# Scatters of the last chunks block by block, and first chunks in another order, in a two-layer expert kernel

### What does this kernel compute?

```python
def ffn(x):                       # x after a layernorm
    xn = rmsnorm(x) * norm_weight
    probs = softmax(xn @ router_w.T + router_b)
    gates, idx = top_k(probs.T, T // e)          # 2048 rows per expert
    xe = xn[idx]
    hmid = gelu(einsum('ech,efh->ecf', xe, fc1_w) + fc1_b)
    ye = einsum('ecf,ehf->ech', hmid, fc2_w) + fc2_b
    out = zeros.at[idx].add(ye * gates)
    return out / max(zeros.at[idx].add(gates), 1e-9)
x = x + 0.5 * ffn(layernorm(x))
x = x + causal_attention(layernorm(x))
x = x + 0.5 * ffn(layernorm(x))
```

### What does the change do?

In the last three chunks each scatter waits for its own block instead of for a whole chunk (before: the last two, and chunk 28 was scattered together with chunk 29). The gate weights of the last two chunks are gathered together, after the scatters of chunk 28 and before those of chunk 29. The steps at which one more block is scattered move from 11, 13, 15, ... to 11, 14, 16, .... In the first layer's second chunk the rows' halves are written block by block. The fourth list of the first expert and the statistics of chunk 2 come before a part of the choice, the gates and the second expert's tiles one block later, the halves of the first weights one block later; the row factors of the next chunk come behind the first low half of a chunk.

```diff
--- before.py
+++ after.py
@@ -338,6 +338,7 @@
             return slice(lo * TG, hi * TG)
 
         LATE = 9
+        CAUGHT = (11, 14, 16, 18, 20, 22, 24, 26)
 
         def scaled(m, t):
 
@@ -354,7 +355,7 @@
 
         def scattered(m):
 
-            return 0 if m < 4 else 4 * (m - 3) + min(max((m - 9) // 2, 0), 8)
+            return 0 if m < 4 else 4 * (m - 3) + sum(m >= step for step in CAUGHT)
 
         def scaled_rows(n):
 
@@ -612,8 +613,8 @@
                     E, c = divmod(n, NC)
                     for t in range(t0, t1):
                         k = TG * c + t
-                        if t == 0 or n >= N0 + LAST - 2:
-                            pool.wait_ge(s_ys, TG * (n + 1) if n < N0 + LAST - 2 else TG * n + t + 1)
+                        if t == 0 or n >= N0 + LAST - 3:
+                            pool.wait_ge(s_ys, TG * (n + 1) if n < N0 + LAST - 3 else TG * n + t + 1)
                             pool.sem_inc(s_passed[0], 1)
                         pool.indirect_dma_start(acc, bass.IndirectOffsetOnAxis(ap=tok[:, E % 3, k:k + 1].bitcast(U32), axis=0),
                                                 scaled_rows(n)[:, t, :], None, compute_op=ALU.add).then_inc(s_sc[n % YS_RING], 16)
@@ -662,12 +663,12 @@
                     if m + 2 < LAST:
                         gather(N0 + m + 2)
                         scatter_blocks(scattered(m - 1), scattered(m))
-                    if m < LAST:
+                    if m == LAST - 2:
+                        scatter(N0 + m - 2)
+                        weights(weighted(m - 1), TG * LAST)
+                    elif m < LAST - 2:
                         weights(weighted(m - 1), weighted(m))
-                    if m + 2 < LAST:
                         roots(N0 + m + 2)
-                    if m == LAST - 2:
-                        scatter_blocks(scattered(m - 1), TG * m)
                     if layer == 0 and m == LAST - 2:
                         first_factors(0)
                     if layer == 0 and m == LAST - 1:
@@ -680,7 +681,7 @@
                         row_low(1)
                         first_factors(2)
                         scatter(m - 1, 2, TG)
-                    elif m >= LAST - 1:
+                    elif m >= LAST - 2:
                         scatter(N0 + m - 1)
 
             def row_low(z):
@@ -1279,7 +1280,12 @@
                         for t in range(t0, t1):
                             dve.wait_ge(s_xsh, TG * n + t + 1)
                             steps.done(dve.tensor_scalar(xe[:, n % 2, t, :], xe[:, n % 2, t, :], zsx[:, n % 2, t:t + 1], zbx[:, n % 2, t:t + 1], ALU.mult, ALU.add))
+                            if n == 1:
+                                steps.sync()
+                                dve.tensor_tensor(xs[:, t, 1, :], xe[:, n % 2, t, :], xs[:, t, 0, :], ALU.subtract).then_inc(s_xsl, 1)
                         steps.sync()
+                    if layer == 0 and n == 1:
+                        return
                     for t in range(t0, t1):
                         dve.wait_ge(s_xsh, TG * n + t + 1)
                         dve.tensor_tensor(xs[:, t, 1, :], xe[:, n % 2, t, :], xs[:, t, 0, :], ALU.subtract).then_inc(s_xsl, 1)
@@ -1317,10 +1323,10 @@
                     if (m, t) == (0, 1):
                         choice_2(layer)
                     if (m, t) == (0, 3):
+                        rows_stats(E0 * NC + 2)
+                        count_slots(0, E0, 3)
                         choice_3(layer)
                         choice_4(layer)
-                    if (m, t) == (1, 0):
-                        count_slots(0, E0, 3)
                     if (m, t) == (1, 1):
                         choice_5(layer)
                         choice_6(layer)
@@ -1332,7 +1338,7 @@
                         tiles(1, E0 + 1, 0, 1)
                         rows_shift(E0 * NC + 3)
                         gate_sums(layer)
-                    if (m, t) == (2, 0):
+                    if (m, t) == (2, 1):
                         tiles(1, E0 + 1, 1, NC)
                     if m >= 2 and t % 2 == 1 and (m, t) != (2, 1):
                         count_slots(1, E0 + 1, 2 * (m - 2) + t // 2)
@@ -1368,30 +1374,31 @@
                     more = ahead < E0 + NE
                     if more and c == 0 and m > 0:
                         tiles(ahead - E0, ahead, 0, 1)
-                    if m not in (0, 2) and m + 1 < LAST:
-                        rows_shift(n + 1)
                     for t in range(TG):
                         if m < LAST:
                             hidden_lo(n, 2 * t)
+                            if t == 0 and m not in (0, 2) and m + 1 < LAST:
+                                rows_shift(n + 1)
                             hidden_lo(n, 2 * t + 1)
                         if m >= 1:
                             y_bias(n - 1, t)
                         if (m, t) == (2, 0):
+                            count_slots(1, E0 + 1, 0)
+                        if (m, t) == (2, 1):
                             gates(layer)
-                            count_slots(1, E0 + 1, 0)
                         if t == 0 and m + 1 < LAST:
                             rows_lo(n + 1)
                         if m < NC:
                             first_turns(m, t)
-                        if t == (3 if m < NC else 2) and m + 2 < LAST and m != 1:
+                        if t == (3 if m < NC else 2) and m + 2 < LAST and m > 1:
                             rows_stats(n + 2)
                         if more:
                             if m >= NC and (c, t) == (0, 0):
                                 tiles(ahead - E0, ahead, 1, NC)
                             if m >= NC and c < 2 and t % 2 == 1:
                                 count_slots(ahead - E0, ahead, 2 * c + t // 2)
-                            if c == 2 and t < 2:
-                                w1_lo(ahead, t)
+                            if c == 2 and t in (1, 2):
+                                w1_lo(ahead, t - 1)
                             if c == 2 and t == 3:
                                 b2_rows(ahead)
                             if c == 3:
```

### Where does the old version spend its time?

The page is one execution under the profiler, slowest core; times in us unless marked ns, Lnnn a source line. Parts: engine busy times, 40 slices in busy tenths (PEclk is TensorE's granted clock), DMA queues, the critical chain, the costliest instruction groups (busy, mean ns, idle before and its releaser), DMA issues.

```text
span 2059.3 us, 42658 instructions
## 1 busy us (share of the span) xinstructions
PE 1955.1 (95%) x15442; PEld 1358.3 (66%) x15442; DVE 1448.4 (70%) x4307; ACT 1399.0 (68%) x2680; POOL 1264.6 (61%) x1428
## 2 busy tenths in 40 slices
PE   8868999999999998799999999869999999999997
PEld 6635666666666665577777777536666666666665
DVE  7788877677777763489989998778655656556542
ACT  8645676666766764578888787556667666666663
POOL 8232788888888784544444443024887777766755
PEclk9979999999999999899999999989999999999999
DMA  9943555555657453556555554224565555655433
GB/s 288 336 143 100 101 101 98 119 98 106 107 94 129 73 81 62 103 121 162 160 159 145 155 149 113 96 72 116 101 121 101 101 102 95 130 93 100 74 60 42
DMA packets 361746, 242.34 MB, mean 118 GB/s; under 512 B 228929, under 2 KB 348993, under 8 KB 361281
## 3 DMA queue, kind: packets, MB, share of 16 engines
q1 hardware_dynamic: 304192, 172.34, 32.7%
q0 software_dynamic: 57344, 67.29, 21.6%
HBM read 121.03 MB, written 84.93 MB: 100 GB/s over the span
## 4 chain that ended last, share of the span: by engine, by line
PE 81%; DVE 5%; issue 5%; ACT 4%; POOL 2%; DMA 2%; SPq 1%; DVEq 0%; POOLq 0%; ACTq 0%
PE ps L1513 25%; PE ps L1514 25%; PE ps L1515 25%; ACT zt_l L734 2%; PE ps L1739 2%; ACT zt_h L734 1%; PE ps L1613 1%; PE ps L1686 1%; DVE bst L1015 1%; POOL xe L596 1%; PE ps L1768 1%; DMA xa<-x_d 0%; POOL out L618 0%; PE ps L1694 0%; PE ps L1731 0%
## 5 line engine op out<-in xcount | busy, mean ns | idle before, releaser
L1289 DVE SCALAR_TENSOR_TENSOR hid_l<-hf,hid_h 128x512 f16<-128x512 f32 x512 | 348.6, 691 | 310.2 <-ACT hid_h L734 308.9
L1513 PE MATMUL ps<-w_h,hid_h 128*128 128x256 f16 x2048 | 558.8, 273 | 3.9 <-DVE hid_l L1289 3.9
L1514 PE MATMUL ps<-w_l,hid_h 128*128 128x256 f16 x2048 | 558.8, 273 | 0.0
L1515 PE MATMUL ps<-w_h,hid_l 128*128 128x256 f16 x2048 | 558.8, 273 | 0.0
L834 ACT ACTIVATE hf<-ps,b 128x512 f32<-128x512 f32 x512 | 346.4, 677 | 137.8 <-PE ps L1515 105.8
L1513 PE MATMUL ps<-xt,w_h 128*128 128x512 f16 x1024 | 388.6, 380 | 13.5 <-ACT hf L834 9.1
L1515 PE MATMUL ps<-xt,w_l 128*128 128x512 f16 x1024 | 388.6, 379 | 0.0
L1514 PE MATMUL ps<-xt,w_h 128*128 128x512 f16 x1024 | 388.6, 379 | 0.0
L734 ACT ACTIVATE hid_h<-hf 128x512 f16<-128x512 f32 x512 | 322.4, 630 | 16.4
L608 POOL DMA_INDIRECT weight<-gate_d,gate_at x256 | 268.3, 1048 | 78.1 <-issue 74.4
L1513 PEld LDWEIGHTS ps<-w_h,hid_h 128*128 128x128 f16 x2048 | 200.7, 98 | 54.7 <-DVE hid_l L1289 4.7
(11 more groups left out here) (295 smaller groups left out, 4146.6 us busy)
## 6 DMA issues: line engine op xcount, KB each, us to landing
w_st<-fc_t SPq DMA_DIRECT2D x32, 1024.0 KB, 5.9
xin<-x SPq DMA_DIRECT2D x32, 512.0 KB, 6.0
xa<-x_d SPq DMA_DIRECT2D x32, 512.0 KB, 4.6
out<-x SPq DMA_DIRECT2D x32, 512.0 KB, 5.3
z_d<-z SPq DMA_DIRECT2D x32, 512.0 KB, 6.1
xt<-xs SPq DMA_TRANSPOSE x256
weight<-gate_d,gate_at POOLq DMA_INDIRECT x256
b_st<-fc_b SPq DMA_DIRECT2D x16, 128.0 KB
```

What stands on the lines that cost most here:

```text
L1289: dve.scalar_tensor_tensor(hid_l[:, n % 2, f, :], hf[:, f % HF, :], HS, hid_h[:, n % 2, f, :], ALU.mult, ALU.subtract).then_inc(s_hl, 1)
L1513: pe.matmul(dst, lh, rh, start=first, stop=False)
L1514: pe.matmul(dst, lh, rl, start=False, stop=False)
L1515: return pe.matmul(dst, ll, rh, start=False, stop=last)
```

### What were the times without the change?

| | |
|---|---|
| time, median of 3 runs | 2059.93 us (2059.39 to 2060.3) |
| the profiled execution's own time | 2061.12 us |
| its span | 2059.3 us |
| TensorE matmul (PE) busy | 1955.1 us (95%) |
| VectorE (DVE) busy | 1448.4 us (70%) |
| ScalarE (ACT) busy | 1399.0 us (68%) |
| GpSimd (POOL) busy | 1264.6 us (61%) |
| TensorE's share of the chain that ended last | 81% |

### What was predicted before the run?

TensorE is busy nearly the whole span, so only its idle places can give time back: 11.6 + 3.4 + 4 = 19 us, predicting 2041 us with a range of 2035 to 2048.

### Faster or slower?

The edit saved 0.79% of the run time.

The changed kernel takes 2043.73 us (median of 4 runs, 2042.66 to 2044.07), beside 2060.11 us for the kernel before (4 runs): a ratio of 0.9921 with a 95% interval of 0.9908 to 0.9933, about 16 us less. The span of the profiled execution went from 2059.3 to 2042.3 us, 17.0 us less. The prediction was 2041 us with a range of 2035 to 2048 us.

What follows compares the result with a forecast made beforehand.

Steps and rivals of the forecast that it cites:

- The hand-over: First expert layer to attention: chunk 28's scatters wait only for chunk 28, so VectorE's x_d load lands in time; gain about 11.6 us.
- The end: End of the kernel: each block's scatter goes when ready, so the last scatter starts about 3.4 us earlier.
- The first chunks: First layer's first chunks: VectorE's and TensorE's waits go, row halves save about 1 us, later gates cost 1; gain about 4 us.
- the way to the other side: Both layers: later gates delay gate table, transposes and weights some 6 us; x_d loads stall VectorE again; about 2066 us.
- The second layer: The second layer's first chunks hardly wait and stay as they are; no gain counted.

### Why was the prediction right, and where a term was off?

**The main cause is chunk 28's wait, as predicted.** The prediction said that VectorE, at the end of the first expert layer, stands for 15.62 us before a load that needs chunk 28's outputs in memory, because the four scatters that write them waited for chunk 29 as well, and that letting them wait for chunk 28 alone gives TensorE back its 9.06 us of idle time and some 2.5 us of matmuls at half clock, 11.6 us in all. The hand-over gave 12.7 us, measured on the starts of VectorE's bias additions before and behind it. Moving these four scatters alone, in the kernel before, gave 12.3 us there and took the kernel from 2061.37 to 2047.47 us; putting GpSimd's order back as it was, with all of VectorE's new order in place, brought the wait back at 15.50 us and the time to 2059.32 us (ratio 0.9995, 0.9985 to 1.0004). The term was 1.1 us too small.

**The end: right in kind, 0.8 us too large.** Predicted was that the last scatter, freed from a train of eight at 1.87 us each, starts about 3.4 us earlier relative to the last block. It was 2.6 us (spans 17.0 us apart, last bias additions 14.40 us apart). The sum let the scatter start as soon as its block was scaled; with a wait of its own for every block the profile shows 0.74 us between the two, where scatters in a train follow each other 0.30 us apart. Here too, chunk 28's scatters were enough: in the kernel before, the train began with them, after 23.66 us of waiting for chunk 29, and moved alone they gave 2.5 us at the end.

**The first chunks: the step that failed.** The prediction took about 4 us from them: VectorE is full there, its two waits of 1.15 and 2.75 us go, the row halves sent one by one save about 1 us, and 1 us was taken off for the later gates. Those waits did go, and so did the 2.98 us that TensorE waited behind them: at the end of chunk 0 the changed kernel was 3.73 us ahead (the last bias addition of the chunk starts that much earlier than in the kernel before). But it was only 0.17 us ahead after chunk 2. The sum counted VectorE's idle time and left out who reads the second expert's lists of rows, which the change makes one block later. TensorE multiplies with these lists at a fixed place in its own order; it now came there 3.7 us earlier and the lists came only 2.2 us earlier (201.85 instead of 204.05), so its wait for them grew from 3.14 to 4.67 us. That took 1.5 us of the lead. The matmuls behind the wait ran at a granted clock of 0.58 over 5 us, where the kernel before had 1.00 behind its own wait, which costs about 2.1 us of matmul time (0.42 x 5), the rest of what was lost.

The later gates held a second limit behind that one: the transposes of chunk 3 queue behind the gate table's write on the sync engine. The prediction named this, but only as the way to the other side, and its sum took 1 us off for another reader, the scaled outputs. In the changed kernel the gate table's write was issued 2.2 us later (199.70 instead of 197.54), and the scaled outputs, which before had waited 0.52 us for their weights at 214.15 us, did not wait for them there. With the lists alone back in their old place, the write came 5.0 us later, at 202.57, TensorE waited 6.62 us for the transposes, 3.71 us for those of the second layer, and the kernel took 2051.11 us instead of about 2043.7. With the lists back and the transposes queued ahead of the gate table it took 2040.45 us and was 3.51 us ahead after chunk 2; with gates and lists back it took 2040.81 us, 1.47 us ahead after chunk 2. The intervals of these two overlap that of the changed kernel, so what the moved lists and gates cost it, 2.8 and 3.8 us by the spans of the profiled executions, is not shown by the times. The Trainium skill, "DMA: Bandwidth & Descriptors", section "Anatomy of one DMA — SWDGE (gpsimd) path", notes of DMA engines in general that they do not wait on semaphores and that any such wait happens on the issuing sequencer before dispatch. The trace of the kernel with the lists alone back agrees: the sync engine issued the transposes at 203.04 us, 0.47 us after the gate table's write at 202.57, though their rows were ready at 196.2.

**The second layer: said to stay, it lost 1.5 us.** The same move of the lists makes TensorE wait there, where it had not waited, and the lead falls from 15.91 to 14.40 us within two chunks:

```profile
1404.50 0.40 PE L1693 MATMUL ps<-counts,tile_of 128*128 128x128 f16 x4 [1.34 <-DVE tile_of L1225]
```

The same 1.5 us are lost in the kernel with VectorE's new order alone and in the one with the row factors back in their old place, which both have the lists late. With gates and lists back nothing was lost there (17.21 us before and after).

**A gain that the prediction did not see.** About 2 us came near chunk 11, where in the kernel before ScalarE waits 3.91 us for gate weights that GpSimd gathers too late:

```profile
407.93 0.51 ACT L734 ACTIVATE ys_more<-yb,weight 128x256 f32<-128x256 f32 x1 [3.91 <-DMA weight<-gate_d,gate_at]
```

In the changed kernel this wait is gone: GpSimd begins to gather those weights at 395.57 us instead of 398.18. GpSimd is the limit there: from 235 us on it works down its program with no pause longer than 0.31 us. Here are the start of that stretch and the first of those gathers, in the kernel before and then in the changed one:

```profile
235.02 1.40 POOL L635 TENSOR_TENSOR zsx<-cx,minus_half 128x4 f32<-128x4 f32 x1 [3.34 <-DVE cx L1269]
...
398.18 1.41 POOL L608 DMA_INDIRECT weight<-gate_d,gate_at  x1 [0.30 <-issue]
```

```profile
234.85 1.40 POOL L636 TENSOR_TENSOR zsx<-cx,minus_half 128x4 f32<-128x4 f32 x1 [3.77 <-DVE cx L1270]
...
395.57 1.02 POOL L609 DMA_INDIRECT weight<-gate_d,gate_at  x1 [0.30 <-issue]
```

The same 105 instructions take 163.2 us in the first and 160.7 us in the second. They take 163.3 us in the other kernel with VectorE's old order (only chunk 28's scatters moved), and 160.7 us in every kernel with VectorE's new order, with the old scatter steps and with the old place of the row factors too. So neither of these made the gain: with VectorE's order alone changed, the same GpSimd instructions are shorter. Which line of that order does it was not tried; it stays open.

The time thus came out near the forecast partly by luck, since errors on both sides in good part cancelled: 3.8 us less than forecast from the first chunks, 1.5 us lost in the second layer and 0.8 us less at the end, against 2 us near chunk 11, 1.1 us more at the hand-over, and 1.1 us between the end of the first layer and the second layer's first chunk whose cause is open (0 to 1.4 us in the other kernels). The sum of 19 us came out as 17.0 us in the spans and 16.4 us in the medians.

### What carries over to other kernels?

Where an engine that everyone waits for stands before a load, follow the load back to the transfer that it needs and to what that transfer waits for: one wait that covers one chunk too many cost 12 us here, and undoing it alone took the kernel from 2061.37 to 2047.47 us, most of the gain. When work is moved later on a full engine, its own order isn't the whole account: list every reader of what is moved, the queues of transfers in which its readers stand with others behind them, and the time at which each reader now arrives, since it may come earlier than before. A piece of a change that gains nothing can hide two limits close behind one another; putting back only the first may make the kernel slower, as the lists alone did.

### What did the runs show of the hardware that was not expected?

The same wait can cost differently from one execution to the next. In the kernel before and in the one where only chunk 28's scatters were moved, the code of the first chunks is the same, and TensorE waits 3.14 us for the same lists. Here are that wait and the stretch behind it in the kernel before:

```profile
204.05 0.40 PE L1686 MATMUL ps<-counts,tile_of 128*128 128x128 f16 x4 [3.14 <-DVE tile_of L1224]
```

```profile
205.00:210.00 5.00, 5.00 (x37) 3.42 (x36) 5.00 (x10) 3.04 (x5) 4.08 (x4) 1.00 0.74 112
```

And in the kernel with only chunk 28's scatters moved:

```profile
204.99 0.61 PE L1688 MATMUL ps<-counts,tile_of 128*128 128x128 f16 x4 [3.14 <-DVE tile_of L1226]
```

```profile
205.00:210.00 5.00, 5.00 (x15) 2.06 (x16) 5.00 (x8) 1.32 (x2) 4.07 (x4) 0.50 0.68 132
```

After the same idle time the granted clock was 1.00 in one and 0.50, the level of 1.2 GHz, in the other. Behind a third wait of 3.14 us, with the gates and lists back in their old place, it was 0.66 over the next 5 us. With such differences the second execution, 0.95 us behind the first after chunk 0, was 3.76 us behind it after chunk 2, by the same code. A lead of a few microseconds in the first chunks, read from one profile, is therefore no more than a hint. The 12 us at the hand-over are more than that: they are seen in every kernel that has the moved scatters and in none that has not.
